# A fused two-layer transformer block: another order of the FFN pieces in rounds two to four, and the GELU bias moved from TensorE to ScalarE in one batch

## The diff under test

In the rounds that have a causal attention and an FFN (rounds two to four) the first norm of the FFN (pieces 1 to 4) gets every second half step instead of successive ones, and the gate, up and down products one or two half steps later. The second half of the expert ranking of batch 0 (pieces 12 to 19) starts three half steps into round five instead of at its first. In the expert FFN of batch 2 the bias is no longer written by a TensorE product of 512 columns: four ScalarE instructions of 128 columns, each with a bias column, take the place of one of 512 columns. Two fills with ones on GpSimd move behind the other constants.

```diff
--- before.py
+++ after.py
@@ -93,10 +93,11 @@
             put(r, 0, "A", a - 1, 6)
             put(r, 6, "N", q - 1, 2)
             if a < B:
-                put(r, 6 + late, "F", f, 5)
-                put(r, 14 + late, "F", f, 2)
-                put(r, 17 + late // 2, "F", f, 17)
-                put(r, 34 + late, "F", f, 1)
+                put(r, 6 + late, "F", f, 1)
+                put(r, 7 + late, "F", f, 4, 2)
+                put(r, 16 + late // 2, "F", f, 2)
+                put(r, 18 + late, "F", f, 17)
+                put(r, 36 + late // 2, "F", f, 1)
                 put(r, 38 + late, "F", f, 12)
             else:
                 put(r, 8, "F", f, 5)
@@ -111,7 +112,8 @@
             for slot in (52, 55, 58, SL - 1):
                 put(r, slot, "S", f, 1)
             if q - 1 == 0:
-                put(r, 52, "N", 0, 20)
+                put(r, 52, "N", 0, 12)
+                put(r + 1, 3, "N", 0, 8)
             if q - 1 == 1:
                 put(r, 51, "N", 1, 5)
                 put(r, 59, "N", 1, 15)
@@ -222,6 +224,7 @@
         w2T = sb("w2T", [P, MF, NE, P])
         gateT = sb("gateT", [P, NE])
         b1T = sb("b1T", [P, MF, NE])
+        b1_col = sb("b1_col", [P, 4, MF])
         b2_sb = sb("b2_sb", [NE, P])
         tile_no = sb("tile_no", [1, NT])
         steps = sb("steps", [P, S // P])
@@ -642,8 +645,6 @@
                 m = ahead_mask[r:r + QS * 2, :]
                 step(pool.affine_select(out=m, in_=m, compare_op=ALU.is_ge, fill=MASKED,
                                         base=0, pattern=[[-1, QS]], channel_multiplier=1))
-            step(pool.memset(v_two[:], 1.0))
-            step(pool.memset(v2_two[:], 1.0))
             step(pool.memset(eps_col[:], QN_EPS))
             step(pool.memset(same_part[:], 0.0))
             for k in range(-3, 4):
@@ -656,6 +657,8 @@
                                   (expert_no, [[1, NE]])):
                 step(pool.iota(tile[:], pattern, base=0, channel_multiplier=0,
                                allow_small_or_imprecise_dtypes=True))
+            step(pool.memset(v_two[:], 1.0))
+            step(pool.memset(v2_two[:], 1.0))
             pool.memset(signs[0:1, 0:1], 1.0).then_inc(consts_ready, 1)
             pool.memset(q_rel[:], 0.0).then_inc(q_rel_zero, 1)
 
@@ -740,8 +743,12 @@
                         pool.tensor_copy(w[:, 0:W1], w1T[:, bass.DynSlice(e, 1), :].rearrange("p a f -> p (a f)"))
                         pool.tensor_copy(w[:, W1:W2].rearrange("p (m d) -> p m d", m=MF),
                                          w2T[:, :, bass.DynSlice(e, 1), :].rearrange("p m a d -> p m (a d)"))
-                        pool.tensor_copy(b1_tile[:, (b * NT + j) % 4, :],
-                                         b1_two[:, bass.DynSlice(e, 1), :].rearrange("p a f -> p (a f)"))
+                        if b == BY_GELU:
+                            pool.tensor_copy(b1_col[:, (b * NT + j) % 4, :],
+                                             b1T[:, :, bass.DynSlice(e, 1)].rearrange("p m a -> p (m a)"))
+                        else:
+                            pool.tensor_copy(b1_tile[:, (b * NT + j) % 4, :],
+                                             b1_two[:, bass.DynSlice(e, 1), :].rearrange("p a f -> p (a f)"))
                         pool.tensor_copy(w[:, W2:W3],
                                          b2_rep[:, bass.DynSlice(e, 1), :].rearrange("p a d -> p (a d)")
                                          ).then_inc(wc_ready.sem, 1)
@@ -997,8 +1004,11 @@
                         act.wait_ge(up_ps.sem, up_ps.at(b, n + 1))
                         if b == BY_GELU:
                             act.wait_ge(down_ps.sem, down_ps.at(b, n - 2))
-                            nc.scalar.activation(hb[:, n % 3, :], ps[:, 1 + m % 2, :], ACT.Gelu_apprx_tanh
-                                                 ).then_inc(hb_ready.sem, 1)
+                            for k in range(MF):
+                                last = nc.scalar.activation(hb[:, n % 3, k * P:(k + 1) * P],
+                                                            ps[:, 1 + m % 2, k * P:(k + 1) * P], ACT.Gelu_apprx_tanh,
+                                                            bias=b1_col[:, m % 4, k:k + 1])
+                            last.then_inc(hb_ready.sem, 1)
                         else:
                             if m >= 2:
                                 act.wait_ge(hx_ready.sem, hx_ready.at(b, n - 1))
@@ -1842,11 +1852,12 @@
                                 pe.wait_ge(hb_ready.sem, hb_ready.at(b, n - 1))
                             else:
                                 pe.wait_ge(hx_ready.sem, hx_ready.at(b, n - 1))
-                        mm(ps[:, 1 + m % 2, :], b1_tile[:, m % 4, :], b1_pick[:],
-                           start=True, stop=False, skip_group_check=True)
+                        if b != BY_GELU:
+                            mm(ps[:, 1 + m % 2, :], b1_tile[:, m % 4, :], b1_pick[:],
+                               start=True, stop=False, skip_group_check=True)
                         for k in range(MF):
                             last = mm(ps[:, 1 + m % 2, k * P:(k + 1) * P], wc[:, m % 4, k * P:(k + 1) * P],
-                                      xgT[:, m % 2, :], start=False, stop=True, skip_group_check=True)
+                                      xgT[:, m % 2, :], start=(b == BY_GELU), stop=True, skip_group_check=True)
                         last.then_inc(up_ps.sem, 1)
                     n = j - 3
                     if 0 <= n < NT:
```

## What the kernel has to compute

```python
def _layernorm(x, axis=-1, eps=1e-05):
    m = jnp.mean(x, axis=axis, keepdims=True)
    v = jnp.var(x, axis=axis, keepdims=True)
    return (x - m) / jnp.sqrt(v + eps)
...
    def _L1_ffn_ref(x, gate_w, w1, b1, w2, b2):
...
        h = jnp.einsum('bsd,fed,bske->bskf', x, w1, oh)
        h = h + jnp.take(b1, topk_idx, axis=0)
        h = jax.nn.gelu(h)
        y = jnp.einsum('bskf,def,bske->bskd', h, w2, oh)
        y = y + jnp.take(b2, topk_idx, axis=0)
        out = jnp.sum(y * topk_probs[..., None], axis=-2)
        return out
...
    x = x + _layernorm(_L0_attn_ref(_layernorm(x, axis=-1), ...), axis=-1)
    x = x + _layernorm(_L0_ffn_ref(_layernorm(x, axis=-1), L0_ffn_w_gate, L0_ffn_w_up, L0_ffn_w_down), axis=-1)
    x = x + _layernorm(_L1_attn_ref(_layernorm(x, axis=-1), ...), axis=-1)
    x = x + _layernorm(_L1_ffn_ref(_layernorm(x, axis=-1), ...), axis=-1)
```

## Baseline

| | before |
|---|---|
| time, median of 3 runs | 856.79 us (856.08 to 861.3) |
| profiled execution, its own time | 865.79 us |
| its span | 863.6 us |
| TensorE busy | 733.8 us (85%) |
| VectorE busy | 414.4 us (48%) |
| ScalarE busy | 502.4 us (58%) |
| GpSimd busy | 180.3 us (21%) |
| mean granted TensorE clock | 0.959 of full speed |

### Its profile

The page is one execution under the profiler, slowest core; times in us unless marked ns, Lnnn a source line. Parts: engine busy times, 40 slices in busy tenths (PEclk is TensorE's granted clock), DMA queues, the critical chain, the costliest instruction groups (busy, mean ns, idle before and its releaser), DMA issues. The chain is left out here.

```text
span 863.6 us, 21030 instructions
## 1 busy us (share of the span) xinstructions
PE 733.8 (85%) x8160; PEld 517.4 (60%) x8160; DVE 414.4 (48%) x1389; ACT 502.4 (58%) x1030; POOL 180.3 (21%) x307
## 2 busy tenths in 40 slices
PE   4779997989789999888999977877787878789994
PEld 2668775757645657565566653465554656467763
DVE  4345536573253564226362724574864646531236
ACT  3455574576566586867668745648654556543231
POOL 6101110000100000010100022043315385136130
PEclk9999997999999999999999998989998999989998
DMA  4610400001500100511001310100511121101010
GB/s 113 205 15 3 152 8 5 5 2 19 173 7 11 17 2 15 150 30 17 9 10 51 98 41 17 52 26 25 159 51 50 31 74 35 36 27 47 19 40 25
DMA packets 72358, 40.43 MB, mean 47 GB/s; under 512 B 42726, under 2 KB 62140, under 8 KB 72132
## 3 DMA queue, kind: packets, MB, share of 16 engines
q1 hardware_dynamic: 70468, 35.81, 15.2%
q0 software_dynamic: 1536, 3.15, 1.2%
q10 hardware_dynamic: 256, 0.13, 0.1%
HBM read 20.98 MB, written 17.96 MB: 45 GB/s over the span
## 5 line engine op out<-in xcount | busy, mean ns | idle before, releaser
L959 ACT ACTIVATE late<-ps,j_bias 128x512 f32<-128x512 f32 x256 | 173.6, 694 | 129.8 <-PE ps L1773 106.3
L1225 DVE TENSOR_REDUCE neg_max<-ps 128x2 f32<-128x32 f32 (+31 forms) x128 | 90.4, 707 | 177.5 <-PE ps L1617 170.3
L1773 PE MATMUL ps<-q_heads,k_parts 128*128 128x512 f32 x256 | 129.8, 525 | 22.8 <-ACT late L959 18.6
L799 ACT ACTIVATE probsT<-ps 128x128 f32<-128x128 f32 (+3 forms) x271 | 102.8, 428 | 77.1 <-PE ps L1632 51.7
L885 ACT ACTIVATE probs<-ps,neg_max 128x16 f32<-128x16 f32 (+31 forms) x256 | 110.4, 493 | 17.4 <-DVE neg_max L1225 17.0
L1632 PE MATMUL ps<-ident,probs 128*128 128x128 f32 x640 | 97.1, 282 | 10.0 <-ACT probs L885 10.0
L1632 PEld LDWEIGHTS ps<-ident,probs 128*128 128x128 f32 x640 | 76.6, 144 | 28.0 <-ACT probs L885 13.1
L667 POOL TENSOR_TENSOR q_wide<-qT,eighth_mask 128x1024 f32<-128x1024 f32 x16 | 31.3, 1955 | 297.6 <-PE ps L1617 168.9
L1773 PEld LDWEIGHTS ps<-q_heads,k_parts 128*128 128x128 f32 x256 | 47.8, 194 | 69.3 <-ACT late L959 44.3
L1788 PE MATMUL ps<-late,v_two 128*9 128x512 f32 x512 | 71.8, 621 | 9.7 <-DVE late L1211 7.1
L1610 PE MATMUL ps<-kT_two,q_wide 64*64 64x262 f32 (+16 forms) x1024 | 74.4, 356 | 4.0 <-ACT probsT L799 2.8
(11 more groups left out here) (271 smaller groups left out, 1159.7 us busy)
## 6 DMA issues: line engine op xcount, KB each, us to landing
k_parts<-k_half SPq DMA_DIRECT2D x16, 256.0 KB, 3.1
q_parts<-q_half SPq DMA_DIRECT2D x16, 256.0 KB, 3.9
k_parts<-k_parts SPq DMA_DIRECT2D x16, 256.0 KB, 3.0
q_heads<-q_parts SPq DMA_DIRECT2D x64, 64.0 KB, 2.1
x_by_expert<-q_heads SPq DMA_DIRECT2D x3, 960.0 KB, 7.7
probsT<-x_by_expert SPq DMA_DIRECT2D x45, 64.0 KB
y_by_expert<-probsT SPq DMA_DIRECT2D x45, 64.0 KB
q_rel<-q_by_token SPq DMA_DIRECT2D x128, 8.0 KB, 2.4
```

Of the source, the lines that this page charges most:

```text
L799: return nc.scalar.activation(o, i, ACT.Copy)
L959: nc.scalar.activation(head_probs[:, i % SLOTS, :], ps[:, banks[i % len(banks)], :], ACT.Exp, bias=j_bias[:]).then_inc(e2_ready.sem, 1)
L1225: nc.vector.tensor_reduce(neg_max[:, n % 4, :], ps[:, k:k + OCT, 0:QS * (n + 1)], axis=AXX, op=ALU.max, negate=True).then_inc(max_ready.se ...
L1773: mm(ps[:, banks[i % R], :], k_parts[:, hg, kc * P:(kc + 1) * P], q_heads[:, hg % 2, g, :], start=True, stop=True).then_inc(s2_ready.sem, 1)
```

## Timing with the edit

The edit saved 1.2% of the run time.

| | before | after |
|---|---|---|
| time, median | 856.93 us (856.08 to 861.3, 5 runs) | 847.42 us (847.2 to 860.44, 5 runs) |
| ratio | 1 | 0.9881 (95% interval 0.9839 to 0.9924) |
| profiled execution, its own time | 865.79 us | 853.48 us |
| its span | 863.6 us | 851.3 us |
| TensorE busy | 733.8 us | 731.4 us |

One run of the kernel after (860.44 us) was in a slower state, with a lower granted clock, and the ratio leaves it out.

What follows compares the result with a forecast made beforehand. TensorE, busy for 85% of the span, was taken to bound the kernel. Terms of 9 us (norm), 4 us (bias) and zero (ranking) summed to 13 us, giving 844 us, with a range of 835 to 854 us.

Steps and rivals of the forecast that it cites:

- The term for the norm: FFN's first norm, rounds two to four: a row maximum between every two pieces saves 8 to 11 us, counted as 9.
- 4 us of waiting: Round two: TensorE's waiting around the FFN's first norm, about 5 us in all, shrinks by 4 us.
- 3 us of slow clock: Round two: of about 9 us at the lower granted clock (1.2 GHz) after the gap, 3 us is saved.
- The term for the bias: End of kernel: dropping the 0.32 us bias product in 15 tiles gives 4.8 us, of which 4 reach the end.
- ScalarE would not mind: End of kernel: ScalarE gets four shorter instructions for one, but is busy for less than half of that stretch.
- The term for the ranking: Round five: copying the attention output before the ranking may regain 2.3 us, but the scatter starts later; counted as zero.
- The strongest way to a slower kernel: Round five: the later scatter makes batch 3's FFN norm and the products behind it slip by 8 us.
- The 862 us: Whole kernel's time if batch 3's chain slips 8 us, spaced norms gain only half and the bias product nothing.

## Looking back

### Why the prediction was right, and which of its terms were not

**The main cause.** The kernel became faster because row maxima of the causal attention now run between the pieces of the FFN's first norm on VectorE. With the new half steps of the FFN alone the kernel took 848.94 us against 857.99 us, ratio 0.9898 (0.9871 to 0.9925), 8.7 us of the 10.2 us that the whole change gave (ratio 0.9881 of 856.93 us). With the norm pieces spaced but the products at their old half steps the ratio was 0.9914 (0.9887 to 0.9942); with the products later but the norm pieces together it was 0.9982 (0.9953 to 1.0011). So the spacing is the cause, and the later products by themselves give nothing that was measured. What it took away is seen in round two: the pieces had stood together between two row maxima 4.6 us apart, for which TensorE waited 3.4 us; with them spaced its longest wait for the exponentials there is 1.1 to 1.6 us.

**The term for the norm, forecast at 9 us, was right in its sum, and less so in its parts.** The forecast took 4 us of waiting and 3 us of slow clock off round two, 3 us off round three and 1 us off round four; that adds up to 11 us, and it counted 9. Over eight profiles (of before, of after and of six kernels with parts of the change), round two took 103.2 to 105.7 us with the pieces together and 99.4 to 101.1 us with them spaced, 4.2 us less by the means (104.5 and 100.3), not 7. Round three took 135.7 to 137.9 us and 132.4 to 135.4 us, 3.3 us less by the means (137.0 and 133.7). In round four nothing was gained: 136.3 to 138.0 us together, 135.4 to 139.5 us spaced, 1.3 us more by the means (136.8 and 138.1). The three rounds together give 6.2 us in the profiles, where the timed runs gave 8.7 us (6.4 to 11.1). No trace places the difference, so that 8.7 fell so near 9 is in part luck.

**How the gain arises was split differently.** The forecast took nearly the whole wait for the exponentials away. Spacing makes the long wait short rather than none: from 130 to 143 us TensorE waited 5.2 us for the exponentials, the longest wait 3.4 us, with the norm together, and 2.6 to 4.0 us, the longest 1.6 us, in the three profiles with it spaced. That is 1.2 to 2.6 us less, where 4 us were forecast; the two pieces with sum plus statistics, and root plus normalising, still take about 2.5 to 3 us each, where an attention step has about 2. The other part is the clock. In the five profiles with the pieces together round two spent 10.2 to 17.1 us at the lower level (1.2 GHz), in the three with them spaced 0 to 6.8 us. Near the end of the gap of 3.4 us the clock fell in all five, for 10.2 us in four and 6.8 us in one; around the shorter gaps it stayed full in one profile, and fell for 6.8 us in the other two, once with no wait longer than 1.1 us there. Another 3.4 to 6.8 us of lower clock, 40 us later, stood in four of the five and in none of the three; why is open. The page "TensorE: Matmul & The Clock Gate" of the Trainium skill, in its part 1 (The HAM clock gate), says that the default is the throttled state and "activity releases the throttle"; the trace of the kernel before agrees: the clock fell at about 137 us, after TensorE had been idle from 134.1 us, and was full again at about 147 us, after it had worked without a gap from 140.6 us. No run separates the two parts, wait and clock.

**The term for the bias, forecast at 4 us, was too large.** It multiplied the 0.32 us between the starts of the bias product and the next product by 15 tiles. A tile became only 0.24 us shorter, since the product had largely run beside the transposition ahead of it, and the end stretch, from the transposition of batch 3's last norm on, 2.2 to 2.9 us shorter (103.6 and 103.8 us in the two profiles without the bias product, 106.0 to 106.5 us in the six with it). The times alone (855.37 us against 857.99 us, ratio 0.9989, 0.9958 to 1.0021) can't tell this gain from none. That ScalarE would not mind held: its four GELU instructions took 1.14 us together in place of 0.60 us, and it waited 0.6 to 1.8 us before them.

**The term for the ranking, counted as zero, had the wrong size.** With the ranking alone put into round five the kernel took 860.12 us against 857.99 us, ratio 1.0038 (1.0012 to 1.0065), 3.3 us slower (1.0 to 5.6). The forecast set a wait of 2.3 us for the copied attention output against a later scatter. That wait belonged to one execution: its value products took 8.7 us, against 3.7 to 5.4 us in five other profiles with the same order, and that execution took 865.79 us where the kernel's median is 856.93 us. The cost that the traces show is another one than the scatter: the ranking's 2.2 us on VectorE had run beside TensorE's value products, and now stand ahead of a division for which TensorE waits 1.79 us, in both profiles with the move. TensorE's wait for the rows of batch 3's norm, which the scatter would lengthen, is 3.2 us with the ranking alone moved and 3.2 us with the fills alone moved. No run takes the 1.79 us apart from the rest of the 3.3 us.

**What didn't come.** The strongest way to a slower kernel was that the FFN chain of batch 3 slips by 8 us in round five. From the first value product of that round to the transposition of that norm it took 21.7 to 22.5 us in five profiles with the old ranking (32.3 us in the disturbed profile of before), 24.3 us with the ranking alone and 28.6 us after. A slip is there, of 2 to 7 us, smaller than the gain of the spaced norm. It is longest after because there the clock was at its lower level from about 509 to 519 us, from near the end of the wait of 1.79 us, where it stayed full with the ranking alone; that is one execution. The 862 us that the forecast gave for this case don't follow from its terms either: 856.8 us, plus 8 us, less 4.5 us is 860 us.

**The sum.** Forecast 9 + 4 + 0 = 13 us; the parts measured one by one are 8.7 + 0.9 - 3.3 and 0.5 for the moved fills, 6.8 us, and the whole is 10.2 us (6.5 to 13.8). The intervals of the parts, each about 2 to 3 us to either side, cover the difference; whether the parts help each other is open. So is in part what lengthens round four to 139.4 and 139.5 us in the two profiles that have both spaced pieces and later products. A wait of 1.9 us for exponentials of the quaternion attention comes with the later products: all three profiles that have them show it, against at most 1.2 us in the other five. The 6.8 us of lower clock stand only in the two; with the later products alone round four took 137.1 us with none, and with the pieces spaced and the old products 135.4 us. No timed comparison shows this cost by itself. The whole change without the ranking's move was not tried.

### What to carry to other kernels

When a long chain of small operations shares an engine with a short operation that feeds the critical engine, put the short one between every two pieces of the chain: with one gap of 3.4 us cut to at most 1.6 us the kernel became 0.9% faster here, partly by less waiting and, as the profiles suggest, partly by less time at the lower clock. Before a term is built on a wait in a profile, compare the profiled execution's own time with the median: here it was 9 us over, and its wait of 2.3 us stood in none of the five other profiles with the same order of the ranking. An instruction that starts just behind another costs what the distance to the next repetition shrinks by when it is gone (0.24 us), not the distance to its neighbour (0.32 us).

### What the runs showed of the hardware that was not expected

GpSimd's fills hold up VectorE. Two VectorE instructions on four columns took 1.09 and 1.08 us beside two fills of 128x1152 on GpSimd of 1.06 us each, and 0.17 us when the fills were elsewhere; they end with the fills to within 0.02 us. The page "GPSIMD Engine Reference" of the Trainium skill, section 1 (Specifications), says that GpSimd's SBUF interfaces are shared with VectorE, with contention for VectorE instructions in a two-port mode or with two SBUF inputs. In round three of the kernel before a `tensor_tensor` on the same four columns, with two SBUF inputs, took 1.95 us from 250.30 us, beside GpSimd's `q_wide` product (1.95 us from 250.28 us); there the trace agrees. The two beside the fills have one SBUF input each, so by that page of the Trainium skill it would be the two-port mode, which the trace doesn't show. That nearly 2 us saved at the very start came to nothing at the end was unexpected too: the next wait, for a DMA, took a third of it at once, 0.5 us of lead were left at the 29th attention step, and the timed runs showed no gain (ratio 0.9994, 0.9971 to 1.0017).
